# A new order of TensorE's cycle in the 16-head context attentions, and row maxima over two PSUM banks in one call

**Profiler page.** The page is one execution under the profiler, slowest core; times in us unless marked ns, Lnnn a source line. Parts: engine busy times, 40 slices in busy tenths (PEclk is TensorE's granted clock), DMA queues, the critical chain, the costliest instruction groups (busy, mean ns, idle before and its releaser), DMA issues. The chain is left out here.

```text
span 6326.3 us, 114698 instructions
## 1 busy us (share of the span) xinstructions
PE 5129.6 (81%) x45710; PEld 3796.8 (60%) x45710; DVE 3313.3 (52%) x5690; ACT 2080.8 (33%) x3883; POOL 954.7 (15%) x423
## 2 busy tenths in 40 slices
PE   6789999976898777777656999885699777777877
PEld 4578888954796444444212888771399444445465
DVE  5367777726443444443797343457633344443453
ACT  1145555521453233332221333340145133333121
POOL 0022222100121000000463222233222000000200
PEclk8889999986898899998766999997699799999875
DMA  1010000011111011100111111124110000000020
GB/s 57 24 29 19 19 20 13 7 34 45 40 43 40 22 33 33 33 28 24 41 46 40 47 53 40 44 58 100 54 47 33 27 18 12 18 18 8 28 88 27
DMA packets 193277, 222.85 MB, mean 35 GB/s; under 512 B 44787, under 2 KB 166468, under 8 KB 184676
## 3 DMA queue, kind: packets, MB, share of 16 engines
q1 hardware_dynamic: 188772, 208.54, 10.6%
q10 hardware_dynamic: 4096, 8.40, 0.6%
HBM read 170.09 MB, written 15.34 MB: 29 GB/s over the span
## 5 line engine op out<-in xcount | busy, mean ns | idle before, releaser
L2350 DVE TENSOR_REDUCE block_max<-PS 128x1 f32<-128x512 f32 (+1 forms) x896 | 505.3, 626 | 568.6 <-PE PS L2231 568.6
L2315 ACT ACTIVATE probs_turned<-PS 128x512 f32<-128x512 f32 (+1 forms) x896 | 434.7, 570 | 739.1 <-PE PS L2252 739.1
L1632 PE MATMUL PS<-input_part,part_up 128*128 128x512 f32 x2304 | 553.4, 393 | 18.6 <-DVEq L1713 8.6
L1645 PEld LDWEIGHTS PS<-part_down,hidden_part 128*128 128x128 f32 x4608 | 548.6, 188 | 2.0
L1645 PE MATMUL PS<-part_down,hidden_part 128*128 128x256 f32 x4608 | 549.1, 281 | 0.0
L1632 PEld LDWEIGHTS PS<-input_part,part_up 128*128 128x128 f32 x2304 | 435.2, 190 | 110.9 <-DVEq L1713 9.3
L1685 ACT ACTIVATE hidden<-PS,b 128x512 f32<-128x512 f32 x384 | 264.7, 689 | 652.5 <-PE PS L1632 638.0
L844 PE MATMUL PS<-context_turned,queries 128*128 128x512 f32 x1728 | 413.2, 383 | 24.6 <-issue 17.6
L876 PE MATMUL PS<-probs_turned,context_part 128*128 128x256 f32 (+2 forms) x3120 | 410.2, 286 | 3.8 <-DVE weighted L953 3.8
L2618 POOL TENSOR_TENSOR fresh<-zT,b_all 128x1024 f32<-128x1024 f32 x64 | 214.3, 3350 | 1166.4 <-DMA c_all<-bc_turned 1028.4
L1721 DVE TENSOR_TENSOR hidden_part<-hidden,hidden_part 128x512 fp32r<-128x512 f32 x384 | 293.5, 773 | 184.4 <-ACT hidden_part L1675 183.7
(11 more groups left out here) (426 smaller groups left out, 8471.1 us busy)
## 6 DMA issues: line engine op xcount, KB each, us to landing
context_rows<-in_ctx SPq DMA_DIRECT2D x40, 768.0 KB
raw_up<-in_L_ffn_W SPq DMA_DIRECT2D x16, 1024.0 KB, 4.8
raw_down<-in_L_ffn_W SPq DMA_DIRECT2D x16, 1024.0 KB, 4.8
ctx_turned<-context_turned SPq DMA_DIRECT2D x16, 800.5 KB, 4.7
context_turned<-ctx_turned SPq DMA_DIRECT2D x16, 800.5 KB
b_all<-bc_turned SPq DMA_DIRECT2D x16, 512.0 KB, 3.5
c_all<-bc_turned SPq DMA_DIRECT2D x16, 512.0 KB, 4.7
raw_up<-in_L_ffn_wg_w SPq DMA_DIRECT2D x8, 1024.0 KB, 4.8
```

Of the source, the lines that this page charges most:

```text
L1632: last = nc.tensor.matmul(PS[:, k % ring + 2 * x, :], bank.parts[name][a][:, c, f * P:(f + 1) * P], h[b][:, c, half * 512:(half + 1) * 512 ...
L1645: last = nc.tensor.matmul(PS[:, 4 + t % outs, 0:DIM], aT[a][:, f, t * P:(t + 1) * P], bank.parts["down"][b][:, f, :], start=(f == 0 and m ...
L2315: nc.scalar.activation(probs[0:kk, t % ring, i, 0:many].rearrange("p k c s -> p (k c s)"), PS[0:kk, (st_fill(t) + i) % banks, 0:many * 2 * ...
L2350: nc.vector.tensor_reduce(part[:, b % 2, chunks[0]:chunks[-1] + 1, i, u // 2], bank, AX_X, ALU.max).then_inc(max_done.sem, 1)
```

**Timings so far.**

| what | before |
|---|---|
| median of three runs | 6329.73 us (6313.21 to 6334.17) |
| profiled execution, time and span | 6328.03 us, span 6326.3 us |
| PE, DVE, ACT busy over the span | 81%, 52%, 33% |
| granted clock of TensorE, mean | 0.875 |
| stretch 2121 to 2897 us (layer 1): PE / DVE / ACT busy | 606.07 / 365.11 / 258.14 us of 776, clock 0.96 |
| stretch 5065 to 5845 us (layer 3): PE / DVE / ACT busy | 595.99 / 329.30 / 262.84 us of 780, clock 0.92 |
| block_max L2350, all 896 calls | 505.3 us busy, 680 ns the median one |
| shift (minus_max L2363), one call of two | 345 ns |

**Task.**

```python
# x: (16, 64, 256), z: (16, 1601, 128), 16 heads of 16 channels
q = (layernorm(x) @ Wq + bq).reshape(B, S, 16, 16)
k = (z @ Wk + bk).reshape(B, T, 16, 16)     # layer 3: no biases
v = (z @ Wv + bv).reshape(B, T, 16, 16)
a = softmax(einsum("bshd,bthd->bhst", q, k) * 0.25, axis=-1)
x = x + einsum("bhst,bthd->bshd", a, v).reshape(B, S, 256) @ Wo + bo
```

**Modification.** TensorE's cycle was: turned scores, values, turned maxima, weighted sum (both key tiles), spread of the row sums, keys, scores, context. It becomes: turned scores, values, weighted sum of the first key tile, scores, keys, weighted sum of the second key tile, turned maxima, spread, context. VectorE reduces two banks of scores in one call where it took one. The copies of the context and of the spread sums out of PSUM pass from VectorE to ScalarE, the reciprocal then reads SBUF, and the spread comes 4 cycles later in each batch (12 where it was 8, behind the batch's start). VectorE takes its maxima ahead of the shift and of the normalization. The core of the diff:

```diff
@@ -2094,25 +2094,25 @@
         return 512 * n, cols, ((u % 2,) if cols == 512 else (0, 1))
 
 
-    turn_at, spread_at = -1, 8
+    turn_at, out_at, spread_at = -1, 7, 12
     fill_no, act_no, dve_no, taken_by = {}, {}, {}, []
     for t in cycles:
         due = []
         if unit(t + v_lead) is not None:
             due.append(("values", t + v_lead))
+        if unit(t + k_lead) is not None:
+            due.append(("keys", t + k_lead))
         if (b := at_batch(t, turn_at)) is not None:
             due.append(("turn", b))
         if (b := at_batch(t, spread_at)) is not None:
             due.append(("spread", b))
-        if unit(t + k_lead) is not None:
-            due.append(("keys", t + k_lead))
         if (n := context_part(t)) is not None:
             due.append(("context", n))
         for fill in due:
             fill_no[fill] = len(taken_by)
-            count = act_no if fill[0] == "keys" else dve_no
+            count, by = (dve_no, side_dve) if fill[0] in ("values", "turn") else (act_no, side_act)
             count[fill] = len(count)
-            taken_by.append((side_act, count[fill]) if fill[0] == "keys" else (side_dve, count[fill]))
+            taken_by.append((by, count[fill]))
 
     def st_fill(t):
         return 4 * (min(t + s_lead, total) + t)
...
@@ -2254,23 +2254,27 @@
                                                         start=False, stop=True, skip_group_check=True)
                     last.then_inc(st_ready.sem, 1)
 
-                def weighted(t):
+                def weighted(t, n):
                     b, j = divmod(t, turns)
-                    if j == 0 and b >= 1:
-                        pe.wait_ge(o_taken.sem, o_taken.at(b))
-                    pe.wait_ge(side_dve.sem, side_dve.at(dve_no["values", t] + 1))
-                    pe.wait_ge(exp_done.sem, exp_done.at(4 * t + 4))
-                    for n, kt in enumerate(tiles_of(j)):
-                        kk = keys_of[kt]
-                        for c in range(DC):
-                            for a in range(2):
-                                g = 2 * c + a
-                                for i in range(groups):
-                                    last = nc.tensor.matmul(PS[32 * i:32 * i + wide, out_bank, g * SEQ:(g + 1) * SEQ],
-                                                            V[0:kk, b % 2, kt, 8 * a + 4 * c + i, :],
-                                                            probs[0:kk, t % ring, i, n, c, a * SEQ:(a + 1) * SEQ],
-                                                            start=(kt == 0 and g == 0), stop=(kt == KT - 1), skip_group_check=True)
-                    last.then_inc(av_done.sem, 1)
+                    if n == len(tiles_of(j)):
+                        return
+                    if n == 0:
+                        if j == 0 and b >= 1:
+                            pe.wait_ge(o_taken.sem, o_taken.at(b))
+                        pe.wait_ge(side_dve.sem, side_dve.at(dve_no["values", t] + 1))
+                        pe.wait_ge(exp_done.sem, exp_done.at(4 * t + 4))
+                    kt = 2 * j + n
+                    kk = keys_of[kt]
+                    for c in range(DC):
+                        for a in range(2):
+                            g = 2 * c + a
+                            for i in range(groups):
+                                last = nc.tensor.matmul(PS[32 * i:32 * i + wide, out_bank, g * SEQ:(g + 1) * SEQ],
+                                                        V[0:kk, b % 2, kt, 8 * a + 4 * c + i, :],
+                                                        probs[0:kk, t % ring, i, n, c, a * SEQ:(a + 1) * SEQ],
+                                                        start=(kt == 0 and g == 0), stop=(kt == KT - 1), skip_group_check=True)
+                    if n == len(tiles_of(j)) - 1:
+                        last.then_inc(av_done.sem, 1)
 
                 def max_turned(b):
                     pe.wait_ge(top_ready.sem, top_ready.at(b + 1))
...
@@ -2290,16 +2294,18 @@
                         scores_turned(t)
                     if unit(t + v_lead) is not None:
                         values(t + v_lead)
+                    if unit(t - 1) is not None:
+                        weighted(t - 1, 0)
+                    if unit(t + s_lead) is not None:
+                        scores(t)
+                    if unit(t + k_lead) is not None:
+                        keys(t + k_lead)
+                    if unit(t - 1) is not None:
+                        weighted(t - 1, 1)
                     if (b := at_batch(t, turn_at)) is not None:
                         max_turned(b)
-                    if unit(t - 1) is not None:
-                        weighted(t - 1)
                     if (b := at_batch(t, spread_at)) is not None:
                         sums_spread(b)
-                    if unit(t + k_lead) is not None:
-                        keys(t + k_lead)
-                    if unit(t + s_lead) is not None:
-                        scores(t)
                     if (n := context_part(t)) is not None:
                         context(n)
 
...
@@ -2330,14 +2336,30 @@
                         act.wait_ge(norm_done.sem, norm_done.at(b - 1))
                     nc.scalar.copy(O[:, b % 2, :], PS[:, out_bank, 0:4 * SEQ]).then_inc(o_taken.sem, 1)
 
+                def sums_out(b):
+                    act.wait_ge(side_ready.sem, side_ready.at(fill_no["spread", b] + 1))
+                    nc.scalar.copy(inverse[:, b % 2, :], PS[:, side, 0:4 * SEQ]).then_inc(side_act.sem, 1)
+
+                def context_out(n):
+                    b, j = divmod(n, turns)
+                    cols = min(512, KEYS - 512 * j)
+                    if j == 0 and b >= 2:
+                        act.wait_ge(stored[b % 2].sem, stored[b % 2].at(16 * (b // 2)))
+                    act.wait_ge(side_ready.sem, side_ready.at(fill_no["context", n] + 1))
+                    nc.scalar.copy(room.y[b % 2][:, 512 * j:512 * j + cols], PS[:, side, 0:cols]).then_inc(side_act.sem, 1)
+
                 nc.scalar.activation(warm[:], core.ident[0:1, 0:1], ACT.Exp)
                 for t in cycles:
                     if unit(t) is not None:
                         exps(t)
-                    if (b := at_batch(t, spread_at - 1)) is not None:
-                        weighted_out(b)
                     if unit(t + k_lead) is not None:
                         keys_out(t + k_lead)
+                    if (b := at_batch(t, spread_at)) is not None:
+                        sums_out(b)
+                    if (n := context_part(t)) is not None:
+                        context_out(n)
+                    if (b := at_batch(t, out_at)) is not None:
+                        weighted_out(b)
 
             @block.vector
             def _(dve):
...
@@ -2345,10 +2367,11 @@
                     b, u = divmod(t + s_lead, turns)
                     lo, cols, chunks = key_cuts(u)
                     dve.wait_ge(s_ready.sem, s_ready.at(t + s_lead + 1))
-                    for i in range(groups):
-                        bank = PS[:, (s_fill(t) + i) % banks, 0:len(chunks) * cols].rearrange("p (c s) -> p c s", s=cols)
-                        nc.vector.tensor_reduce(part[:, b % 2, chunks[0]:chunks[-1] + 1, i, u // 2], bank, AX_X,
-                                                ALU.max).then_inc(max_done.sem, 1)
+                    for i in (0, 2):
+                        bank = PS[:, (s_fill(t) + i) % banks:(s_fill(t) + i) % banks + 2, 0:len(chunks) * cols]
+                        nc.vector.tensor_reduce(part[:, b % 2, chunks[0]:chunks[-1] + 1, i:i + 2, u // 2],
+                                                bank.rearrange("p i (c s) -> p c i s", s=cols), AX_X,
+                                                ALU.max).then_inc(max_done.sem, 2)
 
                 def row_max(b):
                     dve.wait_ge(max_done.sem, max_done.at((b + 1) * turns * 4))
...
@@ -2379,35 +2402,25 @@
                     ins.then_inc(side_dve.sem, 1)
 
                 def normal_out(b):
-                    dve.wait_ge(side_ready.sem, side_ready.at(fill_no["spread", b] + 1))
-                    nc.vector.reciprocal(inverse[:, b % 2, :], PS[:, side, 0:4 * SEQ]).then_inc(side_dve.sem, 1)
-                    dve.wait_ge(side_dve.sem, side_dve.at(dve_no["spread", b] + 1))
+                    dve.wait_ge(side_act.sem, side_act.at(act_no["spread", b] + 1))
+                    nc.vector.reciprocal(inverse[:, b % 2, :], inverse[:, b % 2, :]).then_inc(inverted.sem, 1)
+                    dve.wait_ge(inverted.sem, inverted.at(b + 1))
                     nc.vector.tensor_tensor(oT[:, :, b * SEQ:(b + 1) * SEQ], O[:, b % 2, :].rearrange("p (g s) -> p g s", s=SEQ),
                                             inverse[:, b % 2, :].rearrange("p (g s) -> p g s", s=SEQ),
                                             ALU.mult).then_inc(norm_done.sem, 1)
-
-                def context_out(n):
```

(26 more changed lines are left out.)

**Outcome.** The kernel now needs 6.2% less time.

| what | before | after |
|---|---|---|
| median | 6323.26 us (4 runs, 6313.21 to 6334.17) | 5935.28 us (4 runs, 5915.46 to 5940.18) |
| ratio, 95% interval | | 0.938 (0.9352 to 0.9408) |
| span of the profiled execution | 6326.3 us | 5913.7 us |
| granted clock, mean over the span | 0.875 | 0.896 |

The kernel became 388 us faster, more than the 270 us forecast. The page after, parts 1 and 5, with the groups that answer to the earlier trace rows beside the reduction of the maxima; the columns are as before.

A forecast was written before the change was run, and what follows sets the result against it. TensorE with its waits was taken to bound the two attentions. Some 380 us of removable waits, less 38 us (shift), 29 us (key copies) and 40 us (fill and drain), gave net about 270 us: 6060 us, range 6020 to 6140.

The forecast's parts named there:

- 1.7 us of work: Between scores and next turned scores: keys (two matmuls of 598 ns) and half the weighted sum (half of 1.09 us).
- one reduction of two banks: VectorE's maxima before the turned scores: about 1.2 us for two banks, so the 260.9 us wait ends.
- Together some 380 us of waits: TensorE in both attentions: waits open to removal, on maxima (260.9 us), reciprocal (54.4 us), and most on context and values.
- three terms that come back: Losses in the attentions: shift behind maxima 38 us, ScalarE's copy of the keys 29 us, pipeline fill and drain 40 us.
- Net about 270 us: Whole kernel: gain left from some 380 us of waits after the losses; faster was given chance 0.93.
- a granted clock that falls once PE has no pauses: TensorE's clock, named as a way to lose; 0.2 us longer in each of 224 cycles would make 6375 us.
- The shift behind the maxima: Before the turned scores, once a batch: shift waits behind four banks of maxima, about 1.2 us, 32 times, 38 us.
- The waits on ScalarE's copy of the keys: At the side bank: context and spread wait for this copy about 0.3 us, 96 times, 29 us.
- Fill and drain keep some 40 us: Pipeline filling and draining: some 40 us taken off the waits open to removal.
- no wait arises: Between turned scores and scores: some 1.6 us of TensorE work against two exponentials of 0.52 us each, no new wait.
- The strongest way to the other side: Two-bank reduction far below one element a cycle, and a falling clock; 6375 us if 224 cycles each lengthen 0.2 us.

**Why the prediction was wrong.**

That the kernel would become faster, and that most of the wait on the row maxima would go, held; the size did not. Forecast were 6060 us and a range of 6020 to 6140 us, a gain of 270 us. Measured were 5935.28 us, a gain of 388 us, below the range.

**The main cause: keys and half of the weighted sum now fill the pause before the turned scores.** The forecast counted 1.7 us of work against one reduction of two banks and said that the wait would end. It fell from 260.9 to 30.6 us; a full cycle of layer 3 went from 7.11 to 5.72 us. With the new order alone put into the kernel before, it took 5986.09 us, 340 us less, where the whole change gives 388 us. What is left of this wait stands mostly in cycles with short keys (65 columns, 0.66 us instead of 1.13 us; wait 0.46 us) or with no second half of the weighted sum (wait 0.56 us).

**The step that failed: the sum counted idle time alone and left TensorE's busy time as it was.** "Together some 380 us of waits" less three terms that come back gave "Net about 270 us". Idle time of PE in the two attentions fell by 296 us, 26 us more than that. But the same matmuls also took 91.7 us less, a term that the sum put at nothing: 62.3 us in the steady parts, whose granted clock rose from 0.96 and 0.92 to 1.00, and 29.4 us while the pipeline fills, where it rose from 0.61 and 0.65 to 0.78 and 0.80. The forecast had the clock only as a way to lose, "a granted clock that falls once PE has no pauses". It did the opposite. For the steady parts the runs show what had let it fall: the pause at the reciprocal (1.94 us, once in each batch) on top of the pauses at the maxima. With three matmuls without use put into that pause of the kernel before, and the keys starting as late as ever, it took 6248.44 us, 78 us less; 54.5 us of that lie in the steady parts, at clocks 1.00 and 0.97. With only the copies moved to ScalarE and the spread made later, the pauses at the maxima remained (264.6 us), and the clock was 0.99 and 1.00. With only the new order, the waits on the reciprocal remained (33.5 and 18.7 us), and it was 0.98 and 1.00. So either kind of pause could stay when the other went. Why the clock also rose in the filling was not tested by itself. The Trainium skill, TensorE: Matmul & The Clock Gate, section "A second HAM failure mode: psum-queue depth-cycling", describes a kernel whose short and frequent pauses between groups of matmuls make the clock swing between its two levels. The trace before agrees, with 0.92 in the steady part of layer 3; the kernel with the copies alone shows that pauses of 1.50 us in nearly every cycle are not enough for it here, with 0.99 and 1.00.

**Terms of the sum.** The shift behind the maxima was put at 1.2 us, 32 times, 38 us; the three figures given for it (2.45 and 0.7 us against 2.3 us) make 0.85 us and 27 us, and it cost 30.1 us. The waits on ScalarE's copy of the keys were put at 29 us, for the context and the spread alone, and came to 13.9 us before the context, 10.6 us before the values, 7.4 us before the turned maxima and 5.4 us before the spread, 37.3 us in all, 19.3 us of it at the context and the spread. "Fill and drain keep some 40 us" was too large as a loss: idle time while the pipeline fills fell from 53.3 to 29.8 us, and the filling itself became 52.8 us shorter (99.0 to 70.2 and 83.8 to 59.8 us), the other 29.4 us being busy time. The scores wait 10.0 us on the exponentials where the forecast said that no wait arises.

**The reduction of two banks.** The forecast priced it at 1.2 us, and it takes 1.18 us (2.36 us for two), but it brings nothing. Put alone into the kernel before, it made it 21 us slower, ratio 1.0028 (1.0016 to 1.0041). Taken out of the kernel after, it left 5930.37 us beside 5927.85 us, and in the traces the attentions were then 6 to 8 us shorter without it.

**The strongest way to the other side.** Named were a two-bank reduction that runs far slower and a falling clock: neither came, as one such reduction took 1.18 us against 1.24 us for two single ones, and the clock rose.

**Left open.** The work behind the second attention, untouched, took 479.8 us in the trace before and 460.8 us after, at clocks 0.75 and 0.80. It took 458.8 us in the kernel before with the reciprocal's pause filled, and 479.7 us in the kernel after with single reductions. So neither time belongs to the new order, and the change can't be credited with these 19 us; why the clock differs there was not tested. The attentions alone shrank by 387.8 us, in a second trace of the kernel after by 386.1 us.

**What to carry to other kernels.**

When TensorE waits each cycle for an engine that reads what it has just written, put work that is independent of that reading between the two, enough to cover the time until the first result that is needed: by itself this gave 340 us here. When a pause goes, and the granted clock of its stretch is below 1.00, count the matmuls around it too: here they gave 91.7 us beside 296.0 us of idle time. Count that once for all changes that remove pauses: two of them gave 74.4 and 78.4 us of it alone and 94.3 us together. Fewer, larger calls on an engine that isn't the bottleneck gained nothing here, and put alone into the kernel before they cost 21 us: TensorE, which needs only the first part of the result, was let go 0.12 us later in a cycle.

**What was not expected of the hardware.**

- A pause of 1.94 us before the keys, once in some 50 us, beside pauses of 1.50 us once a cycle, let TensorE's clock fall to 1.2 GHz in some batches (granted clock 0.50 in one stretch of 5 us): 32 matmuls that took 1.08 us took 1.94 us. The pauses of 1.50 us without it left the clock at 0.99 and 1.00.
- 96 matmuls of 256 columns without use, three behind each of 32 spreads (46.7 us of busy time), made the kernel 78 us faster, 54.5 us of it in the steady parts.
- Reducing two banks of 512 columns in one VectorE call takes 1.18 us against 1.24 us for two calls, but TensorE's pause for those two banks grew from 1.50 to 1.62 us.
- The same unchanged work behind the second attention took 460.8, 466.9 and 479.7 us in three traces of kernels with the new order, at clocks 0.80, 0.78 and 0.75.
